# Query and key projections in pieces between the first unit's turns, and the value bias folded into the output bias

### Which function is being tuned?

```python
def attn(x, Wq, bq, Wk, bk, Wv, bv, Wo, bo):          # 16 heads of 16
    q, k, v = (proj(Wq, bq), proj(Wk, bk), proj(Wv, bv))   # x @ W + bias, by head
    scores = einsum('bhqd,bhkd->bhqk', q, k) / sqrt(16) + slopes * distances
    scores = where(causal, scores, finfo.min)
    ctx = einsum('bhqk,bhkd->bhqd', softmax(scores), v)
    return ctx.reshape(b, s, d) @ Wo + bo

def ffn(x, w1, w2, w3):
    hidden = sigmoid(x @ quantize(w1).T) * (x @ quantize(w2).T)
    return hidden @ quantize(w3).T

x = x + attn(layernorm(x), ...)
x = x + ffn(layernorm(x), ...)
```

### What does the change do?

The four projections of chunk 1 in the head become two (heads 0 to 7 of keys and queries); these and the value projection beside them are cut in two pieces each, placed between other turns of unit 0, and the last piece comes after the swap. The other two projections become side groups of steps 5 and 7. The wait for the head's PSUM banks moves behind the first turns of unit 1. On the DMA queue the second store pair goes away from the head, and the loads of unit 2 come ahead of the stores of chunk 1. The value bias is no longer added to the values: it is multiplied with Wo once (side group "bo") and added to the output bias, and ScalarE copies the value groups out of PSUM instead of VectorE adding the bias. All through the kernel the swap stands behind the first head of the step two before its unit, and the per-row work of the norms is spread over the four heads of a step. In the feed-forward part the last slice of the down projection is done for both halves at the end, and one memset moves from the last "up" group to the first.

```diff
-        return ([("wo", c, 0), ("wo", c, 1), None, None, ("x2T", c, 0)] + up[0]
-                + [("x2T", c, 1), ("down", c, 0)] + up[1] + [None, None, ("down", c, 1)])
+        return ([("wo", c, 0), ("wo", c, 1), None, None, None, ("x2T", c, 0)] + up[0]
+                + [("x2T", c, 1), ("down", c, 0)] + up[1] + [None, ("down", c, 1)])
...
-            lst = lst[6:] + [None, ("gamma",)] + [None] * 6
+            lst = [None, lst[6], lst[7], ("gamma",), None, lst[4], None, lst[5], ("bo",), None]
...
-    TERN_STEPS, EARLY_TURNS = range(4, 10), 2
-
-
-    SIDE_COST = {"xT": (0.9, 0), "k": (1.7, 0), "q": (1.7, 0), "v": (1.7, 0.6), "w": (0.4, 0), "wo": (1.7, 1.4), "gamma": (0.4, 0.3),
+    TERN_STEPS, EARLY_TURNS = range(4, 10), [3, 2, 2, 2, 2]
...
+    swap_in = {first_step[u] - 2: u for u in range(1, NU)}
+
+    def swap_after(s, h):
+        return swap_in.get(s) if h == 0 else None
...
-    head_between = {3 + 2 * i: g for i, g in enumerate(pre_groups(0)[-1:] + pre_groups(1)[:6])}
-    head_groups = head_first + list(head_between.values())
+    V01, XT, K10, Q10 = pre_groups(0)[-1], pre_groups(1)[:KT], ("k", 1, 0), ("q", 1, 0)
+    head_between = {3: (V01, 0), 5: (V01, 1), 6: (XT[0], None), 7: (XT[1], None), 10: (K10, 0), 12: (K10, 1), 15: (Q10, 0)}
+    head_groups = head_first + [V01, *XT, K10, Q10]
     head_splits = [g for g in head_first if g[0] in "kq"]
+    HEAD_BANKS = [0, 1, 2, 3, 0, 1, 2, 3, 0, 1, 2, 1]
...
-            store_parts(("k", 1, 0))
-            store_parts(("q", 1, 0))
             load_m(0)
-            store_parts(("k", 1, KT - 1))
-            store_parts(("q", 1, KT - 1))
+            load_k(2)
+            load_q(2)
+            store_parts(K10)
+            store_parts(Q10)
             load_raw(1, w2)
             sp.dma_start(w_rows[2], w3.rearrange("(t p) n -> p t n", p=P)).then_inc(raw_in[2], 32)
-            load_k(2)
-            load_q(2)
...
-                s = max(0, first_step[v - 1] - 5)
+                s = max(1, first_step[v - 1] - 5) if c >= 1 else 1
...
-            for g in pre_groups(1)[2:6]:
-                split_lo(g)
-            for n in range(2, QSLOTS):
-                query_zeros(n)
-                query_ones(n)
-            for n in range(3, QSLOTS):
-                key_rows(n)
+            query_zeros(2)
+            query_ones(2)
+            split_lo(K10)
+            split_lo(Q10)
+            key_rows(3)
...
+                elif kind == "v":
+                    need_side(act, g)
+                    t0 = g[1] * TPC + 2 * g[2]
+                    nc.scalar.activation(vals[:, t0:t0 + 2, :, 0:HD].rearrange("p t h d -> p (t h) d"),
+                                         bank(g).rearrange("p (a d) -> p a d", d=HD), ACT.Copy).then_inc(side_a, 1)
...
+            side_op(("v", 0, 0))
             size_of_weights(0)
-            for g in head_between.values():
+            for g in (V01, *XT, K10, Q10):
...
-                if s < 2:
-                    size_of_weights(1 + s)
+                if s in (1, 2):
+                    size_of_weights(s)
...
+                own = range(2) if piece is None else [piece]
+                if piece == 1:
+                    pass
...
-                    for k in range(KT):
+                    for k in own:
                         ins = pe.matmul(w, (wk_s if kind == "k" else wq_s)[:, k, g[2] * P:(g[2] + 1) * P],
                                         xnT[:, k, :], start=k == 0, stop=k == KT - 1)
...
+                elif kind == "bo":
+                    pe.wait_ge(wo_in, 32)
+                    pe.wait_ge(bv_ok, 1)
+                    for m in range(KT):
+                        ins = pe.matmul(w[:, 0:D], bv_w[:, m, :], wo_s[:, m, :], start=m == 0, stop=m == KT - 1)
...
-                    for i in range(2):
-                        for f in range(FT):
-                            if i == 0:
-                                pe.wait_ge(lo_ok, up_no[("up", g[1], g[2], f)] + 1)
-                            for part in range(2):
-                                ins = pe.matmul(w[:, i * D:(i + 1) * D], hT_of(g)[:, part, f, i * P:(i + 1) * P],
-                                                w3T[:, f, :], start=f == 0 and part == 0,
-                                                stop=f == FT - 1 and part == 1)
-                ins.then_inc(side_ready, 1)
+                    for f, i in [(f, i) for i in range(2) for f in range(FT - 1)] + [(FT - 1, i) for i in range(2)]:
+                        if i == 0:
+                            pe.wait_ge(lo_ok, up_no[("up", g[1], g[2], f)] + 1)
+                        for part in range(2):
+                            ins = pe.matmul(w[:, i * D:(i + 1) * D], hT_of(g)[:, part, f, i * P:(i + 1) * P],
+                                            w3T[:, f, :], start=f == 0 and part == 0 and i == 0,
+                                            stop=f == FT - 1 and part == 1 and i == 1)
+                if piece != 0:
+                    ins.then_inc(side_ready, 1)
...
-                    side_group(head_between[k])
+                    side_group(*head_between[k])
             swap_max(0)
+            side_group(Q10, 1)
             pe.wait_ge(rows_ok, 1)
-            for g in head_groups:
-                if in_s_bank[number[g]] > 0:
-                    need_empty(pe, g)
             for s, (u, j) in enumerate(steps):
-                early = EARLY_TURNS if j == 0 and u <= NHG else 0
+                early = EARLY_TURNS[u] if j == 0 and u <= NHG else 0
                 for h in range(early):
                     for use in turns_after(s, h):
                         max_turn(*use)
+                if s == 0:
+                    for g in head_groups:
+                        if in_s_bank[number[g]] > 0:
+                            need_empty(pe, g)
...
-                if step_swap[s]:
-                    swap_max(step_swap[s])
+                    if swap_after(s, h):
+                        swap_max(swap_after(s, h))
...
+            def means(t0, t1):
                 for t in range(t0, t1):
                     ins = nc.vector.bn_aggr(mv[:, t, :], st[:, t, :])
                 link(ins)
...
+            def scale_row(dst, src, t):
+                return nc.vector.tensor_scalar(dst[:, t, :], src[:, t, :], mv[:, t, 0:1], rstd[:, t:t + 1],
+                                               ALU.subtract, ALU.mult)
...
-                if kind == "v":
+                if kind == "bo":
                     need_side(dve, g)
-                    t0 = g[1] * TPC + 2 * g[2]
-                    for t in range(2):
-                        ins = nc.vector.tensor_tensor(vals[:, t0 + t, :, 0:HD],
-                                                      bank(g)[:, t * D:(t + 1) * D].rearrange("p (h d) -> p h d", h=H),
-                                                      bv_b[:, :].rearrange("p (h d) -> p h d", h=H), ALU.add)
-                    ins.then_inc(side_v, 1)
+                    dve.wait_ge(wo_in, 32)
+                    nc.vector.tensor_tensor(bo_b[:, :], bank(g)[:, 0:D], bo_b[:, :], ALU.add).then_inc(side_v, 1)
...
-                if m == FT - 1 and g[1:3] == (NCH - 1, 1):
-                    nc.vector.memset(hT_of(g)[rows:P, :, m, :].bitcast(F32), 0.0)
+                if m == 0 and g[1:3] == (NCH - 1, 1):
+                    nc.vector.memset(hT_of(g)[FROWS[FT - 1]:P, :, FT - 1, :].bitcast(F32), 0.0)
...
-            dve.wait_ge(w_in, 32)
-            side_op(("v", 0, 0))
+            dve.wait_ge(bv_in, 16 * KT)
             dve.wait_ge(const_ok, 1)
+            for m in range(KT):
+                ins = nc.vector.tensor_scalar(bv_w[:, m, :], ones, bv_c[:, m:m + 1], None, ALU.mult)
+            ins.then_inc(bv_ok, 1)
...
-                if step_swap[s]:
-                    split_max(step_swap[s])
+                    if swap_after(s, h):
+                        split_max(swap_after(s, h))
+                    if c >= 1 and ph == POST_AT[c] + 3:
+                        if h == 0:
+                            rstds += 1
+                            dve.wait_ge(rstd_ok, rstds)
+                        ins = scale_row(xn2, x1, h)
+                        if h == TPC - 1:
+                            ins.then_inc(xn2_ok, 1)
+                    if ph == LN_AT[c]:
+                        if h == 0:
+                            dve.wait_ge(x_in, 16 * (c + 3))
+                        ins = nc.vector.bn_stats(st[:, h, :], xin[:, h, :])
+                        if h == TPC - 1:
+                            link(ins)
+                    if ph == LN_AT[c] + 2:
+                        if h == 0:
+                            rstds += 1
+                            dve.wait_ge(rstd_ok, rstds)
+                        ins = scale_row(xin, xin, h)
+                        if h == TPC - 1:
+                            ins.then_inc(xn_ok, 1)
...
-                if c >= 1 and ph == POST_AT[c] + 3:
-                    rstds += 1
```

(57 more changed lines are left out.)

### Where does the old version spend its time?

The page is one execution under the profiler, slowest core; times in us unless marked ns, Lnnn a source line. Parts: engine busy times, 40 slices in busy tenths (PEclk is TensorE's granted clock), DMA queues, the critical chain, the costliest instruction groups (busy, mean ns, idle before and its releaser), DMA issues.

```text
span 653.8 us, 10880 instructions
## 1 busy us (share of the span) xinstructions
PE 602.7 (92%) x3484; PEld 373.4 (57%) x3484; DVE 465.6 (71%) x1211; ACT 359.6 (55%) x766; POOL 187.3 (29%) x396
## 2 busy tenths in 40 slices
PE   7867788999899989999999999999999999999887
PEld 4544345556566646555556665555555556555486
DVE  5736688877787876677887787778788888411176
ACT  3334444755563546647655555467676665677521
POOL 7453632144432331232112331103200400424200
PEclk9978788999999989999999999999999999999989
DMA  6764644555131314534131131156141310011000
GB/s 201 247 216 110 169 112 115 138 178 145 36 99 36 81 36 111 185 100 115 35 83 34 36 99 33 51 136 147 39 111 35 83 35 1 3 44 42 1 18 33
DMA packets 27309, 57.65 MB, mean 88 GB/s; under 512 B 5044, under 2 KB 14772, under 8 KB 23796
## 3 DMA queue, kind: packets, MB, share of 16 engines
q1 hardware_dynamic: 27252, 56.95, 31.2%
HBM read 40.82 MB, written 14.80 MB: 85 GB/s over the span
## 4 chain that ended last, share of the span: by engine, by line
PE 71%; DVE 15%; issue 5%; ACT 4%; DMA 3%; SPq 1%; POOL 1%; ACTq 0%; DVEq 0%; POOLq 0%
PE pO L1069 20%; PE pS L1056 18%; PE pM L1035 16%; PE pM L1010 5%; DVE pm L1232 5%; PE pM L1019 2%; PE pM L952 2%; PE pM L996 2%; DVE pM L1235 2%; ACT probs L883 2%; DMA qst<-parts 1%; PE pS L1010 1%; DVE st L1122 1%; PE pM L960 1%; DMA parts<-qk_hl 1%
## 5 line engine op out<-in xcount | busy, mean ns | idle before, releaser
L883 ACT ACTIVATE probs<-pS 128x512 f32<-128x512 f32 (+3 forms) x640 | 301.3, 545 | 194.4 <-PE pS L1056 191.9
L1232 DVE TENSOR_REDUCE pm<-pM 128x1 f32<-128x512 f32 x384 | 238.5, 680 | 44.3 <-PE pM L1035 43.8
L1056 PE MATMUL pS<-qst,kst 128*128 128x512 f32 (+3 forms) x640 | 245.9, 404 | 6.0 <-ACT probs L883 4.2
L1035 PE MATMUL pM<-kst,qst 126*128 126x512 f32 (+3 forms) x640 | 230.7, 390 | 21.7 <-DVE pm L1235 5.4
L1056 PEld LDWEIGHTS pS<-qst,kst 128*128 128x128 f32 x640 | 120.0, 192 | 94.1 <-issue 50.3
L1035 PEld LDWEIGHTS pM<-kst,qst 126*128 126x128 f32 x640 | 122.1, 194 | 63.6 <-DVE pm L1232 15.5
L1235 DVE CUSTOM_DVE_ANT_0 pM<-pM,mask 128x128 f32<-128x128 f32 (+3 forms) x256 | 118.5, 518 | 45.1 <-PE pM L1035 44.6
L766 POOL TENSOR_SCALAR_AFFINE_SELECT probs<-probs 128x128 f32<-128x128 f32 x256 | 79.6, 323 | 240.6 <-ACT probs L883 234.0
L1069 PE MATMUL pO<-probs,vals 128*17 128x512 f32 (+3 forms) x1280 | 137.6, 545 | 0.0
L1069 PEld LDWEIGHTS pO<-probs,vals 128*17 128x17 f32 x1280 | 30.3, 98 | 68.1 <-issue 40.1
L1198 DVE SCALAR_TENSOR_TENSOR work<-work,pM 128x256 f32<-128x256 f32 (+1 forms) x38 | 15.9, 419 | 31.7 <-ACT work L873 28.1
(11 more groups left out here) (153 smaller groups left out, 409.5 us busy)
## 6 DMA issues: line engine op xcount, KB each, us to landing
kst<-parts SPq DMA_DIRECT2D x78, 256.0 KB
qst<-parts SPq DMA_DIRECT2D x30, 256.0 KB, 4.0
parts<-qk_hl SPq DMA_DIRECT2D x28, 256.0 KB, 2.9
ctx_dram<-ctx_raw SPq DMA_DIRECT2D x15, 256.0 KB, 3.8
xin<-in_L_attn_x SPq DMA_DIRECT2D x5, 512.0 KB, 5.9
out<-work SPq DMA_DIRECT2D x8, 256.0 KB, 2.2
work<-ctx_dram SPq DMA_DIRECT2D x7, 256.0 KB
work<-rden_dram SPq DMA_DIRECT2D x7, 256.0 KB
```

Source lines behind the costliest of these rows:

```text
L883: nc.scalar.activation(probs[:, n % PSLOTS, q0:CH], pS[:, n % SBANKS, q0:CH], ACT.Exp)\
L1035: pe.matmul(max_bank(x)[:, 0:N], qst[0:R_MAX, u % QSLOTS, h, t * P:(t + 1) * P], kst[0:R_MAX, n % KSLOTS, h, 0:N], start=True, stop=True). ...
L1056: pe.matmul(pS[:, n % SBANKS, q0:CH], kst[0:R_END, sl, h, b:b + P], qst[0:R_END, u % QSLOTS, h, q0:CH], start=True, stop=True).then_inc(sc ...
L1232: nc.vector.tensor_reduce(dst, bank, AX.X, ALU.max).then_inc(max_free, 1)
```

### How fast was the old version?

| what | value |
|---|---|
| measured time | 656.02 us (655.22 to 658.75) |
| profiled execution | 655.49 us, its span 653.8 us |
| TensorE busy | 602.7 us (92%) |
| VectorE busy | 465.6 us (71%) |
| ScalarE busy | 359.6 us (55%) |
| GpSimd busy | 187.3 us (29%) |

### What did the forecast say?

TensorE was taken to bound the kernel from 100 to 580 us, with the holes in the first 100 us. Of 12.6 us, 1 us was taken off for returning work: 656.0 - 11.6 = 644.4 us, between 637.5 and 650.5.

### Faster or slower?

The kernel now needs 2.7% less time.

The changed kernel took 639.91 us, the median of 4 runs (635.68 to 641.24), against 657.07 us before in the same comparison (655.22 to 658.75): a ratio of 0.9728, 95% interval 0.9672 to 0.9785. It is 17.2 us faster.

The account below looks back on a forecast made before the run.

Parts of the forecast that it names:

- 9.5 us for the head: First 100 us: 2.2 us for earlier scores, 3.8 us for two projections and 3.5 us for the queries.
- scores no longer held back: Start: row maxima there near 38.7 us, scores began at 42.3 us; 2.2 us counted (40.9 - 38.7).
- two projections out of the head: Start: two of four projections, 1.88 us each, leave and return in steps where VectorE is the limit; 3.8 us.
- no wait for the queries of unit 2: Start: later queries asked for ahead of the stores, so TensorE's wait for them goes; 3.5 us.
- 3 us forecast for the swaps and the norm rows together: Steady part: later swap and rows scaled per head recover 3 us of waits, 2.8 us for maxima, 2.3 us for rows.
- The feared other side: 11 units after the fourth swap: late maxima hold scores about 1.3 us each, 14 us, giving 660 us; slower had chance 0.04.
- no price of its own: VectorE's value additions, 0.76 us a pair, go to ScalarE, 55% busy; no gain counted.
- 0.6 us of cost: The bias product through Wo was said to cost 0.6 us.
- Tail: 0.7 us forecast: End of the kernel: the reordered last down-projection and the earlier memset give 0.7 us.

### Why was the prediction right in direction, and which terms were mis-sized?

The forecast was 644.4 us, from 637.5 to 650.5 us; measured were 639.91 us against 657.07 us before. Direction and range held, and the gain was 17.2 us instead of 11.6 us from 656.0 us.

**Main cause: the head of the program, and in it the order of the DMA queue.** The prediction put most of the gain in the first 100 us, 9.5 us for the head, the work ahead of the first scores. With the whole head put back alone the kernel took 650.45 us, so the head is worth 10.5 us by the medians and some 12.5 us by the ratios to before. The term held in sum, but not its parts. It was built as 2.2 us (scores no longer held back) plus 3.8 us (two projections out of the head) plus 3.5 us (no wait for the queries of unit 2; a unit is one chunk of 512 queries with one group of 4 heads, and unit 2 is the third). With only the loads put back behind the raw feed-forward weights, and the rest of the new head kept, the kernel took 649.00 us: 9.1 us of the 10.5 hang on this order, and with the old load order the other two terms bring 1.5 us (650.45 - 649.00, with overlapping ranges). The step that failed is adding the three as if they were independent. The scores did begin 6.5 us earlier (35.84 against 42.34 us), close to the 6.0 us of the first two terms, but TensorE works through its instructions in order and reaches the first turn of unit 2, a product that needs these queries, about 7 us after the first scores. If the queries are still asked for behind the raw weights, the earlier start is spent there: that wait was 3.5 us before and 9.7 us with the earlier start and the old load order, and unit 0 ended at 65.15 us in place of 54.77 us. The price of the load order was mis-sized: 3.5 against 9.1 us. The new load order with the old head was not run; there it could take away a wait of 3.5 to 4.0 us and what the clock costs behind it.

**What the prediction left out: the clock.** The sum priced waits alone. Before, TensorE stood from 35.8 to 40.9 us and was granted 0.50 of full speed from 40 to 44 us; the changed kernel has 1.00 there. Up to the end of chunk 0, the first four units (120.68 against 107.02 us) the trace of the changed kernel has 6.0 us less of idle TensorE, and 7.7 us less of busy TensorE for about the same instructions, at a mean clock of 0.98 in place of 0.90. This trace is that of the fastest run. The four runs of the changed kernel go with their mean granted clock: 635.68 us at 0.994, 638.86 at 0.988, 640.96 at 0.980, 641.24 at 0.980. So the part of the clock in the 17.2 us stays open. With the old head and 30 useless transposes in its first hole, the clock behind that hole rose from 0.50 to 1.00. The time fell from 650.45 to 648.05 us with overlapping intervals, but unit 0 ended later (68.64 against 66.97 us), so this fall was not won at the hole.

**Steady part: 3 us forecast for the swaps and the norm rows together.** The norm rows hold it all and more. With them in one block again, and the transposes that read them one step earlier again, the kernel took 646.11 us, 6.2 us over the changed kernel; at like clocks the runs lie 4 to 6 us apart (642.77 us at 0.987 against 638.86 at 0.988, and 646.85 and 645.37 at 0.981 against 640.96 and 641.24 at 0.980). In the traces 4.7 us of it lie between chunk 0 and the last unit (495.9 against 491.2 us), the rest in chunk 0, where the clock differs from run to run. The term was read from the waits for normalised rows alone (2.3 us). A maximum behind the block came late as well: a wait of 1.6 us for a maximum ahead of an "up" group, a product of the feed-forward part, became 0.7 us. The spreading and the later place of the transposes were put back together, so these runs do not part them.

**Swaps: forecast as a gain, measured as none.** The swap is the transpose that hands a unit's negated row maxima on. The change put it three heads earlier for the first four swaps after the head of the program and one head later for the other 11. With the swaps at their old places the kernel took 634.67 us (634.38 to 635.75), 5.2 us less than the changed one by the medians, with overlapping intervals: no gain, and perhaps a cost. The prediction counted on part of the 2.8 us of waits before the swap. In the traces from 110 to 575 us the swap's line waits 2.2 us with the new places and 1.9 us with the old ones, so nothing was recovered there. In the first 110 us, where they are the earlier ones, the new places bring 10.0 us of waits for the negated maxima (1.7 us with the old ones). Not all of that is lost time: from the first saved context to the fourth TensorE stands idle 10.0 against 6.2 us, and the stretch is 52.3 against 51.2 us long, at a clock of 0.97 against 0.93. The feared other side, about 14 us of late maxima in the later units, did not come: the only wait there for the DMA of the maxima is 1.0 us.

**Bias: no price of its own, and 0.6 us of cost.** With the bias back on VectorE the kernel took 637.70 us (634.97 to 641.93), inside the changed kernel's spread. Leaving VectorE's additions without a price did no harm that these runs can see, though in the trace the first scores begin 1.9 us later with them (37.74 against 35.84 us).

**Tail: 0.7 us forecast.** From the last saved context to the end the traces have 37.2 us before and 35.8 us after, at like clocks (0.95 and 0.93). TensorE's wait for the last slice of the hidden layer fell from 1.4 us to 0.2 us. The same tail took 34.2 us in three other traces, where it ran at a clock of 1.00, so a lower clock costs it 1.6 us. This part has the traces alone behind it; it was not run by itself.

The parts do not close to a sum. Put back one at a time, the head's 10.5 us and the norm rows' 6.2 us come near the 17.2 us, but by the same medians the swaps count 5.2 us and the bias 2.2 us the other way, and four runs of one unchanged kernel lie 5.6 us apart.

### What carries over to other kernels?

When an early part of an in-order engine's program is shortened, look up the next transfer that it will wait for and move that transfer too: here the shorter head with the old load order was worth 1.5 us, and with two loads ahead of bulk weights 10.5 us. Do not add waits that follow each other on one engine as if they were independent, and treat a long wait at the start of a stage as dearer than its length when the granted clock is low behind it. Look whether small blocks of work on the engine that is second busiest can be spread between its urgent instructions: here, together with a later place for the transposes that read the rows, this gave 4.7 us in the steady part, and 0.9 us of it showed not under the wait for the rows (2.3 us) but under a wait for a maximum behind them.

### What did the runs show of the hardware that was not expected?

In these traces a long pause of TensorE is followed by the lower clock. In the kernel with the new head and the old load order TensorE stood for 9.7 us; the granted clock was 0.50 of 2.4 GHz from 48 to 52 us within the pause, and still 0.50 from 52 to 56 us when work had begun again. With the old head, thirty transposes in a pause of 5.7 us left 2.0 us of it and kept the clock at 1.00 from 40 to 44 us, where it was 0.50 without them. The Trainium skill says in "TensorE: Matmul & The Clock Gate", Part 1, that the lower of the two levels, 1.2 and 2.4 GHz, is the state of rest and that activity lifts it; the trace agrees with its 0.50. The same page of the Trainium skill says under "HAM oscillation — how this bites in real kernels" that waits for transfers send TensorE back to the slow level and the work behind them starts slow; the 0.50 from 52 to 56 us, behind a wait for a transfer, agrees.

The same 256 KB loads of the queries took 4.8 us from issue to landing in the changed kernel and 9.5 us when they were issued behind the raw weights, with a DMA share of 1.02 to 1.07 from 40 to 52 us. The changed kernel has a share as high from 40 to 48 us (1.04 and 1.07), but its queries had been asked for at 35.40 us. With the new head in place, the position in the queue's order was worth 9.1 us of 640 us.
